# Four-layer cross-attention: the feed-forward way down as three float32r products, with split weights in quarters and one ring of eight banks

**Profiler page.** How to read it: one execution, slowest core, us unless ns; L and a number is a source line. 1 busy time by engine, 2 the same in 40 slices (tenths; PEclk the granted TensorE clock), 3 DMA queues, 4 the chain that set the end, 5 groups by cost and what they waited for, 6 DMA issues and landing times. The chain is left out here.

```text
span 2446.2 us, 47922 instructions
## 1 busy us (share of the span) xinstructions
PE 2232.2 (91%) x18336; PEld 1822.3 (74%) x18336; DVE 1385.1 (57%) x2720; ACT 1252.7 (51%) x3692; POOL 651.5 (27%) x635
## 2 busy tenths in 40 slices
PE   5999967999888799999999999999996989999788
PEld 3666635877667688888888888888885866777667
DVE  4787733444431566666666766666663019899820
ACT  3777743454421454444445444444443229999821
POOL 4434202111130533030302412020013007677520
PEclk9999988999989999999999999999996989999989
DMA  3000001000010201010100000000002020000000
GB/s 125 15 15 11 2 1 53 2 2 2 2 35 16 64 16 44 1 44 1 35 10 16 29 21 25 16 20 1 1 1 103 1 53 2 2 2 2 2 9 26
DMA packets 33472, 50.60 MB, mean 21 GB/s; under 512 B 2400, under 2 KB 21856, under 8 KB 32224
## 3 DMA queue, kind: packets, MB, share of 16 engines
q1 hardware_dynamic: 33248, 47.53, 6.6%
HBM read 45.43 MB, written 2.10 MB: 19 GB/s over the span
## 5 line engine op out<-in xcount | busy, mean ns | idle before, releaser
L682 ACT ACTIVATE l_probs<-l_s_psum,l_neg_max 128x129 f32<-128x129 f32 x512 | 181.4, 367 | 266.9 <-DVE l_neg_max L733 266.9
L755 DVE TENSOR_TENSOR x<-x,l_o_psum 128x512 f32<-128x512 f32 x256 | 176.0, 687 | 189.1 <-PE l_o_psum L636 187.3
L2163 ACT ACTIVATE l_probs<-l_probs,l_neg_max 128x128 f32<-128x128 f32 x512 | 210.0, 524 | 0.0
L263 ACT ACTIVATE l_mlp_hT<-l_mlp_psum,cols 128x512 f32<-128x512 f32 x112 | 77.2, 689 | 241.3 <-PE l_mlp_psum L147 241.3
L1236 DVE TENSOR_REDUCE l_neg_max<-l_psum 128x2 f32<-128x512 f32 x256 | 164.5, 682 | 47.7 <-PE l_psum L1032 47.5
L667 ACT ACTIVATE l_KT<-l_k_psum,cols 128x512 f32<-128x512 f32 x128 | 88.2, 689 | 197.6 <-PE l_k_psum L147 197.6
L1994 POOL TENSOR_TENSOR l_probs<-l_probs,l_mask_add 128x512 f32<-128x512 f32 x128 | 161.9, 1285 | 86.9 <-DVE l_probs L2220 86.9
L522 POOL TENSOR_TENSOR l_head_w_high<-l_head_raw,one 128x768 fp32r<-128x768 f32 x32 | 46.9, 1467 | 516.2 <-PE l_o_psum L636 516.2
L289 DVE TENSOR_TENSOR x<-x,l_mlp_psum 128x256 f32<-128x256 f32 x48 | 20.2, 421 | 277.5 <-PE l_mlp_psum L249 277.5
L636 PE MATMUL l_o_psum<-l_head_w_high,l_context_low 128*128 128x256 f32 x512 | 156.0, 305 | 8.6 <-DVE l_context_low L738 8.6
L1171 ACT ACTIVATE l_PT<-l_psum 128x512 f32<-128x512 f32 x256 | 132.1, 603 | 55.3 <-PE l_psum L1060 52.7
(11 more groups left out here) (265 smaller groups left out, 6279.2 us busy)
## 6 DMA issues: line engine op xcount, KB each, us to landing
l_head_raw<-in_l_heads SPq DMA_DIRECT2D x32, 384.0 KB, 3.1
l_w<-in_l_w SPq DMA_DIRECT2D x4, 1024.0 KB, 8.4
l_ctx_in<-in_ctx_T SPq DMA_DIRECT2D x16, 256.0 KB, 5.5
l_value_raw<-in_l_values SPq DMA_DIRECT2D x8, 512.0 KB, 3.7
l_value_rows<-in_l_rows SPq DMA_DIRECT2D x8, 512.0 KB, 5.1
l_x_in<-in_x_T SPq DMA_DIRECT2D x16, 128.0 KB, 2.2
l_x_in<-in_ctx_T SPq DMA_DIRECT2D x16, 128.0 KB, 2.3
values<-in_l_w SPq DMA_DIRECT2D x2, 1024.0 KB, 6.0
```

What stands on the lines that cost most here:

```text
L682: last = act.activation(probs[:, i, :], scores[:, i // 2, i % 2, :], ACT.Exp, bias=neg_max[:, i:i + 1], scale=1.0, accum_out=den[:, i:i + 1])
L755: dve.tensor_tensor(out=x, in0=x, in1=o_bank[:, :], op=ALU.add).then_inc(o_free, 1)
L2163: last = act.activation(p, p, ACT.Exp, bias=neg_max[:, s % SCORES3, m:m + 1], scale=1.0, accum_out=den[:, u % 2, 4 * r + m:4 * r + m + 1])
```

**Timings so far.**

| what | value |
| --- | --- |
| median of 3 runs | 2445.43 us (2444.54 to 2448.07) |
| the profiled execution's own time | 2448.24 us |
| its span in the profile | 2446.2 us |
| TensorE matmul busy | 2232.2 us (91%) |
| TensorE weight load busy | 1822.3 us (74%) |
| VectorE busy | 1385.1 us (57%) |
| ScalarE busy | 1252.7 us (51%) |
| GpSimd busy | 651.5 us (27%) |

**Reference program.**

```python
h = layer_norm(r)
out = r + gelu(h @ W1 + b1) @ W2 + b2
```

**Change tried.**

`mlp` is replaced by two functions. `feed_forward0`, for layer 0, keeps the plain float32 way down but gives TensorE the way up of group g + 1 before the way down of group g; the remainder of W1 is made on GpSimd. `feed_forward`, for layers 1 to 3, has:

- the way down as three float32r products: W2 is split in high and low parts, and so is the hidden tile. GELU writes to a ring of three float32 tiles; VectorE rounds each to its high part and subtracts for the low part.
- W1 and W2 split in quarters, the high parts by ScalarE and the low parts by GpSimd, each quarter with its own count of a semaphore.
- one ring of eight PSUM banks for the way up and the way down, in the program order of `FEED_ORDER`.
- in layer 3 a store for each of the 16 batches in place of one for four.
- in layer 1 the split of the context (128 x 2048, twice) on GpSimd in place of VectorE.

`Ring` and `Order`, which it calls, were in the kernel before: a ring hands the n-th job bank n mod 8 with that bank's two semaphores, and an order runs each engine through the steps that it has a function for.

```diff
-def mlp(c, name, w1, b1, w2, func, width, hidden, finish, load_ahead=None, n_ready=None, beside=None):
...
-        hT = sb("hT", [P, 2, ft, BANK])
...
+def feed_forward0(c):
...
+            def up(g):
+                pe.wait_ge(n_ready, g + 1)
+                for f in range(2):
+                    n = 2 * g + f
+                    if n >= 4:
+                        pe.wait_ge(up_free, n - 3)
+                    product(pe, up_banks[n % 4][:, :], [w[:, f * P:(f + 1) * P] for w in w1_parts],
+                            [part[:, g % 2, :] for part in n_parts], start=True, stop=True).then_inc(up_full, 1)
+            def down(g):
+                if g >= 2:
+                    pe.wait_ge(down_free, g - 1)
+                for f in range(2):
+                    pe.wait_ge(up_free, 2 * g + f + 1)
+                    last = pe.matmul(down_banks[g % 2][:, :], w2[:, f, :], hT[:, g % 2, f, :],
+                                     start=(f == 0), stop=(f == 1))
+                last.then_inc(down_full, 1)
+            up(0)
+            for g in range(groups):
+                if g + 1 < groups:
+                    up(g + 1)
+                down(g)
...
+        @block.scalar
+        def _(act):
+            act.activation(w1_parts[0][:, :], w1[:, 0, :], ACT.Copy).then_inc(w1_rounded, 1)
+            for g in range(groups):
+                for f in range(2):
+                    act.wait_ge(up_full, 2 * g + f + 1)
+                    if g >= 2 and f == 0:
+                        act.wait_ge(down_full, g - 1)
+                    act.activation(hT[:, g % 2, f, :], up_banks[(2 * g + f) % 4][:, :], ACT.Gelu,
+                                   bias=c.col("l0_b1", f), scale=1.0).then_inc(up_free, 1)
...
+        @block.gpsimd
+        def _(pool):
+            pool.wait_ge(w1_rounded, 1)
+            pool.tensor_tensor(out=w1_parts[1][:, :], in0=w1[:, 0, :], in1=w1_parts[0][:, :].bitcast(F32),
+                               op=ALU.subtract).then_inc(w1_ready, 1)
...
+        @block.vector
...
+            split(0)
+            split(1)
+            for g in range(groups):
+                if g + 2 < groups:
+                    split(g + 2)
+                add(g)
...
+class Feed:
...
+        self.w1_high, self.w1_low = (sb(f"w1_{n}", [P, 2, FF], F32R) for n in ("high", "low"))
+        self.w2_high, self.w2_low = (sb(f"w2_{n}", [P, 8, D], F32R) for n in ("high", "low"))
+        if not parts:
+            self.n_parts = [sb(f"n_{n}", [P, 2, 2, BANK], F32R) for n in ("high", "low")]
+            self.n_high, self.n_low = sem("n_high"), sem("n_low")
+        self.h = sb("h", [P, 3, BANK])
+        self.h_parts = [sb(f"h_{n}", [P, 8, BANK], F32R) for n in ("high", "low")]
+        self.w1_rounded, self.w1_ready = sem("w1_rounded"), sem("w1_ready")
+        self.w2_rounded, self.w2_ready = sem("w2_rounded"), sem("w2_ready")
+        self.h_rounded, self.h_ready = sem("h_rounded"), sem("h_ready")
+        self.x_biased = sem("x_biased")
+
+    def use(self, work):
+        self.work = work
...
+    def quarter1(self, q):
+        return [w[:, :, q * 256:(q + 1) * 256] for w in (self.w1[:, :, :], self.w1_high[:, :, :], self.w1_low[:, :, :])]
+    def quarter2(self, q):
+        return [w[:, 2 * q:2 * q + 2, :] for w in (self.w2[:, :, :], self.w2_high[:, :, :], self.w2_low[:, :, :])]
+    def scalar(self, act):
+        def w1_high(q):
+            raw, high, _ = self.quarter1(q)
+            act.activation(high, raw, ACT.Copy).then_inc(self.w1_rounded, 1)
+        def w2_high(q):
+            raw, high, _ = self.quarter2(q)
+            act.activation(high, raw, ACT.Copy).then_inc(self.w2_rounded, 1)
+        def gelu(g, f):
+            n = 8 * g + f
+            bank, full, free, k = self.work("up", g, f)
+            act.wait_ge(full, k + 1)
+            if n >= 3:
+                act.wait_ge(self.h_ready, n - 2)
+            act.activation(self.h[:, n % 3, :], bank[:, :], self.func, bias=self.c.col(self.b1, f), scale=1.0)\
+                .then_inc(free, 1)
+        return {"w1_high": w1_high, "w2_high": w2_high, "gelu": gelu}
+    def gpsimd(self, pool):
+        def w1_low(q):
+            raw, high, low = self.quarter1(q)
+            pool.wait_ge(self.w1_rounded, q + 1)
+            pool.tensor_tensor(out=low, in0=raw, in1=high.bitcast(F32), op=ALU.subtract).then_inc(self.w1_ready, 1)
+        def w2_low(q):
+            raw, high, low = self.quarter2(q)
+            pool.wait_ge(self.w2_rounded, q + 1)
+            pool.tensor_tensor(out=low, in0=raw, in1=high.bitcast(F32), op=ALU.subtract).then_inc(self.w2_ready, 1)
+        def biased(b):
+            x = self.c.x[:, b, :]
+            pool.tensor_tensor(out=x, in0=x, in1=self.c.row(self.finish), op=ALU.add).then_inc(self.x_biased, 1)
+        return {"w1_low": w1_low, "w2_low": w2_low, "biased_b2": biased}
+    def vector(self, dve):
+        def split(g, t):
+            high, low = self.token_parts(g, t)
+            high, low = (part.rearrange("p (b s) -> p b s", b=4) for part in (high, low))
+            if g >= 2 and t == 0:
+                self.filled(dve, "up", g - 2, 7)
+            dve.tensor_copy(high, self.tokens(g, t)).then_inc(self.n_high, 1)
+            dve.wait_ge(self.n_high, 2 * g + t + 1)
+            dve.tensor_tensor(out=low, in0=self.tokens(g, t), in1=high.bitcast(F32), op=ALU.subtract)\
+                .then_inc(self.n_low, 1)
+        def h_split(g, f):
+            n = 8 * g + f
+            high, low = (part[:, f, :] for part in self.h_parts)
+            full = self.h[:, n % 3, :]
+            _, _, free, k = self.work("up", g, f)
+            dve.wait_ge(free, k + 1)
+            if g and f == 0:
+                self.filled(dve, "down", g - 1, 3)
+            dve.tensor_copy(high, full).then_inc(self.h_rounded, 1)
+            dve.wait_ge(self.h_rounded, n + 1)
+            dve.tensor_tensor(out=low, in0=full, in1=high.bitcast(F32), op=ALU.subtract).then_inc(self.h_ready, 1)
+        def added(g, n):
+            bank, full, free, k = self.work("down", g, n)
+            b = 4 * g + n
+            dve.wait_ge(full, k + 1)
+            dve.wait_ge(self.x_biased, b + 1)
+            x = self.c.x[:, b, :]
+            dve.tensor_tensor(out=x, in0=x, in1=bank[:, 0:D], op=ALU.add).then_inc(free, 1)
+        return {"split": split, "h_split": h_split, "added_b2": added}
+    def tensor(self, pe):
+        def claim(*job):
+            bank, full, free, k = self.work(*job)
+            if k:
+                pe.wait_ge(free, k)
+            return bank, full
+        def up(g, f):
+            pe.wait_ge(self.w1_ready, f // 2 + 1)
+            bank, full = claim("up", g, f)
+            for t in range(2):
+                if not self.parts:
+                    pe.wait_ge(self.n_low, 2 * g + t + 1)
+                last = product(pe, bank[:, :], [w[:, t, f * P:(f + 1) * P] for w in (self.w1_high, self.w1_low)],
+                               self.token_parts(g, t), start=(t == 0), stop=(t == 1))
+            last.then_inc(full, 1)
+        def down(g, n):
+            bank, full = claim("down", g, n)
+            for f in range(8):
+                pe.wait_ge(self.w2_ready, f // 2 + 1)
+                pe.wait_ge(self.h_ready, 8 * g + f + 1)
+                last = product(pe, bank[:, 0:D], [part[:, f, n * P:(n + 1) * P] for part in self.h_parts],
+                               [w[:, f, :] for w in (self.w2_high, self.w2_low)], start=(f == 0), stop=(f == 7))
+            last.then_inc(full, 1)
+        return {"up": up, "down": down}
+FEED_ORDER = [("split", 0, 0), ("split", 0, 1)]
+for _q in range(4):
+    FEED_ORDER += [("w1_high", _q), ("w1_low", _q)]
+for _q in range(4):
+    FEED_ORDER += [("w2_high", _q), ("w2_low", _q)]
+for _g in range(4):
+    FEED_ORDER += [("biased_b2", 4 * _g + _n) for _n in range(4)]
+    for _f in range(8):
+        FEED_ORDER += [("up", _g, _f), ("gelu", _g, _f), ("h_split", _g, _f)]
+    FEED_ORDER += [("split", _g + 1, _t) for _t in range(2) if _g < 3]
+    for _n in range(4):
+        FEED_ORDER += [("down", _g, _n), ("added_b2", _g, _n)]
+        FEED_ORDER += [("stored", 4 * _g + _n)]
+def feed_forward(c, name, func, finish, load_ahead=None, parts=None, beside=None):
...
+        feed = Feed(c, sb, sem, name, func, finish, parts)
+        banks = [ctx.enter_context(nc.psum_tensor(f"{name}_mlp_psum{i}", [P, BANK], F32)) for i in range(8)]
+        work = Ring(banks, [sem(f"work{i}_full") for i in range(8)], [sem(f"work{i}_free") for i in range(8)],
+                    order.place("up", "down"))
+        feed.use(work)
...
+            def store_batch(b):
+                if store:
+                    _, _, free, k = work("down", b // 4, b % 4)
+                    sync.wait_ge(free, k + 1)
+                    sync.dma_start(c.out[b], c.x[:, b, :]).then_inc(stored, 16)
...
+        def _(dve):
```

(119 more changed lines are left out.)

**Estimate beforehand.** TensorE was taken to bound all four feed-forward stages. Layers 1 to 3 were to give 50 us (16 to 17 each) and layer 0 8 us, less 3 us for disturbance and waits: 55 us less, 2390 us, range 2378 to 2408.

**Effect.** Run time went down by 1.1%.

The median fell from 2444.98 us to 2418.36 us (four runs each): ratio 0.9893, 95% interval 0.9874 to 0.9912, or 26.6 us less. The forecast was 55 us less, 2390 us, with 2378 to 2408 as its range; the time lies 10 us above that range.

The account below looks back on a forecast made before the run.

Parts of the forecast that it names:

- The float32r way down: Layers 1 to 3: three float32r products replace each float32 matmul, 2.5 us less per group, 10 us per stage.
- The fear that two semaphore waits before every three products: Way down: weight loads cannot run ahead, 0.25 us for each of 384 triples, 96 us, ending at 2486 us; slower 0.03.
- The gaps before the way down: Layers 1 to 3: TensorE's 0.98 us idle before each way down mostly goes, four gaps, some 4 us per stage.
- The earlier first product: Layers 1 to 3: first product starts about 2.5 us after the stage does instead of 5.7, 3 us less.
- Layer 0: Layer 0's stage: 0.82 us gaps before eight ways down close and the granted clock rises earlier, together 8 us.
- VectorE follows TensorE: Layers 1 to 3: VectorE's added split, 1.11 us a hidden tile, stays below TensorE's some 1.4 us for six products.
- the term of 3 us for the disturbance: First groups: 3 us taken off the gain for VectorE and GpSimd disturbing each other and for extra semaphore waits.
- The forecast's 1 us for a GpSimd instruction of 256 columns: Split of W1: GpSimd's subtraction takes 1 us per 256 columns, so at most 2 us a quarter.

**Why the prediction was half right.**

**The main cause of what was missed.** (The way up is the product with W1, the way down the product with W2; a group is 512 rows.) The changed kernel gained 26.6 us (2444.98 to 2418.36) instead of 55, because VectorE's new split of the hidden tiles (each 128x512 tile of values after GELU is written as a high and a low part), on which TensorE now waits, ran while GpSimd worked beside it in SBUF. VectorE's cast and subtraction waited for the GpSimd instruction in flight: 0.43 and 0.69 us a tile alone, 0.96 and 1.11 us beside 1.01 us bias additions, 1.5 and 1.67 us beside 1.46 us subtractions of weights, 3.22 and 4.98 us beside a 3.60 and a 4.68 us split of the context. TensorE stood 17.3 us in 19 waits for these tiles, and after such waits it ran for a while at a granted clock of 0.50, the lower of its two levels (6.5 us in layer 3's first way down). With nothing changed but the time at which GpSimd adds the bias and splits the context, namely while TensorE is on the way down, the kernel took 2387.25 us, 31.1 us less.

**The float32r way down: right.** The forecast took the pace of six products of attention, 0.118 us each, for the new way down. In the changed kernel nine steps took 1.08 us, 0.12 us each, wherever TensorE does not wait and its granted clock is 1.00. The fear that two semaphore waits before every three products would keep weight loads from running ahead, at 0.25 us a triple, a price that no row shows, did not come true: those nine steps cross three triples and stay even.

**The gaps before the way down: right in the groups without GpSimd.** The forecast let the first seven eighths of a sum cover the split of the last tile, and expected the idle 0.98 us a group to go. From the second group on in layers 2 and 3, the time from one group's last addition to the next's is 22.42 us, and TensorE does not stand in it; in layer 3 before it was 25.95 us. The 3.5 us between them are what the forecast had for the products and the gap of one group (2.5 and 0.98).

**The earlier first product: right.** Forecast: from 5.7 us after the start of a stage to about 2.5. Measured in layers 1 and 3: 2.35 us.

**Layer 0: right in kind, too small.** Forecast 8 us for the closed gaps and the earlier clock; the stage went from 45.77 to 34.46 us, 11.3 us (10.1 to 10.8 us in the profiled executions of the four experiments). The eight gaps of 0.82 us make 6.6 us of it. The products reached their full pace 5.3 us after the start of the stage instead of 11.0, and the rest fits that; the forecast's 8 us had left 1.4 us for it.

**VectorE follows TensorE: this is the step that failed.** The forecast added a cast of 0.42 us and a subtraction of 0.69 us, from rows of layer 0 in which GpSimd stood still, to 1.11 us a tile, set it against the 1.4 us that TensorE needs for six products, and called it enough; for the disturbance by GpSimd and for semaphore waits it took off 3 us in all. Yet the change itself puts GpSimd's work into the same microseconds: 12 us of weights, 16 us of bias and, in layer 1, 17 us of context. Beside the bias a tile took 2.0 us, beside the weights 3.1, and both are above 1.4. So the term of 3 us for the disturbance was mis-sized: it measured some 28 (58 us summed, 30.5 us seen in the stages), or 29 to 32 in the three large stages alone, which together gave 19.1 us instead of the 48 to 51 forecast for them, and 48.7 with the bias and the context moved.

The trace of the kernel before already showed the disturbance, in layer 3, where the same kind of cast ran first beside GpSimd's bias additions and then without them:

```profile
2333.71 1.21 DVE L271 CAST l_mlp_n_high<-nT_late 128x1024 fp32r<-128x1024 f32 x1
...
2363.06 0.69 DVE L271 CAST l_mlp_n_high<-nT_late 128x1024 fp32r<-128x1024 f32 x1
```

The forecast's 1 us for a GpSimd instruction of 256 columns came from those additions (16.00 us for 16), so it was itself a disturbed figure: over all 48 such additions of that kernel the median is 0.74 us.

**What of the loss belongs to what.** Moving only the context split took layer 1 from 113.14 to 106.32 us and left the others within 0.7 us. Moving the bias as well took layers 1, 2 and 3 to 99.16, 106.00 and 96.06 us, 7 to 8 us each. In layer 3 that is mostly the first way down, 19.3 us to 12.2: 4.1 us of it are waits for hidden tiles (4.5 us to 0.4), and the other 3 go with the clock (granted 0.82 and 1.00 on average). Over the three stages the waits fell by 15.0 us (17.3 to 2.3), of the 29.6 us that these stages gained; that the rest is the clock in layers 1 and 2 too was not worked out. The weights' low parts still run beside the first two tiles there, and TensorE waits only 0.4 us for a tile in that stage: VectorE splits the later tiles at 1.1 us each and has nearly caught up by the way down.

**How it is known that turns are taken.** That VectorE waits for the single GpSimd instruction in flight, and the two take turns, is set apart from its rivals by three readings. The same GpSimd work at the same place in smaller instructions took 2403.35 us, 15.0 us less than the changed kernel, although GpSimd's own time for the low parts of W2 in layer 3 rose from 5.85 to 8.13 us; a rate shared by the amount of work would have made it no better. Sixty-eight more GpSimd additions in layer 3 lengthened its second and third groups from 22.42 to 27.24 and 26.87 us and left the fourth, before which they had ended, at 22.42; so the loss does not need the start of a stage, where TensorE's clock is still low. And VectorE's addition of a PSUM bank to x took 0.42 us beside GpSimd's context split as well as without it. The page "SBUF — State Buffer" of the Trainium skill, section "Who interferes with whom", states that VectorE and GpSimd share one pair of SBUF ports, that it is an exclusive lock, that a VectorE instruction with two SBUF inputs contends for it with a GpSimd instruction that reads SBUF, that a cast can do so in a two-port mode, and that whichever issues first has the pair for the whole instruction while the other fully blocks. The trace agrees in the main: 3.22 us for a 0.43 us cast that started 0.67 us into a 3.60 us GpSimd instruction. It is not exact to the last tenth: the cast ended 0.29 us after that instruction, less than its own 0.43. In which mode the cast ran no run shows.

**What to carry to other kernels.**

When a change puts VectorE on the path of TensorE, its instruction times are to be read from a stretch in which GpSimd is as busy as it will be there; if both read SBUF, take about the length of one GpSimd instruction, read where both are busy, as the time of one of VectorE's, where that is longer than its own. Work on GpSimd that is in no hurry (a bias for a later sum, data for the next stage) then costs by its place: put behind a semaphore of the way down, in which VectorE mostly reads PSUM, the same additions here cost little: TensorE waited 2.3 us for hidden tiles in the three stages instead of 17.3. If it cannot be moved, cutting it into shorter instructions gave back 15.0 of the 31.1 us here.

**What the runs showed of the hardware.**

An addition on VectorE of one SBUF and one PSUM operand was not held up by GpSimd at all: 0.42 us for 128x256 in layer 1, at 703.05 and at 705.93 us of the span, while GpSimd's 4.62 us context subtraction was in flight, as in the groups in which GpSimd stood still. The same page of the Trainium skill, in the same section, says that a VectorE instruction with at most one SBUF input outside the two-port modes does not contend with GpSimd, and the trace agrees.

The hold-up goes both ways. A GpSimd bias addition of 128x256 took 1.01 us while VectorE's casts and subtractions took turns with it, and 0.74 us (the median of 48) with the additions moved to the way down, where VectorE reads PSUM for most of the time. The turns overlap in part: alone, two additions (0.74 us each) and one tile's cast and subtraction (0.43 and 0.69) add up to 2.6 us, and taking turns they needed 2.0 us. What overlaps was not tried.
